# Constant multiplies on TensorE ahead of layer norms, a routing step and the turns of a graph layer

## What was changed

`fill(bank, n)` issues n multiplies of the unit matrix, read as f16, with 256 columns each, into a bank of PSUM whose content nobody reads. It is called ahead of the wait in each `transpose_tokens(n)`, with 80, 20, 25, 51 and 20 multiplies for the norms 0 to 4, ahead of the wait for the routing with 19, and in the first graph layer ahead of each turn's wait for the normalized probabilities with 3.

```diff
+FILLS = (80, 20, 25, 51, 20, 19)
...
+            ident16 = ident[:].bitcast(F16)
+
+            def fill(bank, n):
+
+                for _ in range(n):
+                    nc.tensor.matmul(bank[:, 0:2 * P], ident16[:, 0:P], ident16, start=True, stop=True)
+
...
-            def turn_probs(u, par):
+            def turn_probs(u, par, layer):
                 if not isinstance(u, int) or u:
                     pe.wait_ge(S["pt_ev"], u)
+                if layer == 0:
+                    fill(pt_bank, 3)
                 pe.wait_ge(S["norm_done"], u + 1)
                 for g in range(4):
                     mm = nc.tensor.transpose(pt_bank[:, P * g:P * (g + 1)], p_turn[:, par, g], ident[:])
...
-                    turn_probs(u, par)
+                    turn_probs(u, par, at(u))
...
             def transpose_tokens(n):
 
+                fill(ps_s[:, 0, 0], FILLS[n])
                 for h in range(2):
                     pe.wait_ge(S["hn_ready"], 2 * n + h + 1)
...
             small_product("route", wroute, 64)
+            fill(ps_s[:, 0, 0], FILLS[5])
             pe.wait_ge(S["route_ready"], 1)
```

## What the kernel has to compute

```python
x = x + _L0_xattn_ref(ctx_4096, _layernorm(x), W_lin1, b_lin1, W_lin2, b_lin2, W_conv1, W_conv2, W_conv3)
x = x + _L0_attn_ref(_layernorm(x), wq, wk, wv, wo)
x = x + _L0_ffn_ref(_layernorm(x), W_base, b_base, W_gate, W_thr, b_thr, A_w, B_w)
x = x + _L1_xattn_ref(_layernorm(x), ctx_4096, Wq, Wk, Wv, Wo)
x = x + _L1_attn_ref(_layernorm(x), wq, wk, wv, wo)
x = x + _L1_ffn_ref(_layernorm(x), router_weight, router_bias, expert_bias)

# the graph layer, for each point, k = 10 neighbours in 4 orders, heads of 64
qh = x.astype(float16).astype(float32).reshape(B * N, k, nheads, 64)
attn = softmax(einsum('bihd,bjhd->bhij', qh, qh) / 8)
out = einsum('bhij,bjhd->bihd', attn, qh).reshape(B * N, k, 512) @ W_lin.T + b_lin

# the last block
scores = softmax(flat @ router_weight.T + router_bias)
topk_w, topk_idx = top_k(scores, 8)
out = flat * topk_w.sum(-1, keepdims=True) + w_dense @ expert_bias
```

## Baseline

| what | value |
|---|---|
| time, median of 3 (range) | 1309.68 us (1305.51 to 1316.04) |
| the profiled execution's own time | 1312.93 us |
| its span | 1311.1 us |
| mean granted clock of TensorE | 0.947 |
| TensorE busy | 1088.5 us (83%) |
| VectorE busy | 942.1 us (72%) |
| ScalarE busy | 674.1 us (51%) |
| start to start, f16 multiplies of 128x512 at full clock (near 1100 us) | 0.216 us |
| first graph layer, first to last turn | 229 to about 505 us |
| idle ahead of the transposes behind norms 0 to 4 | 9.85, 3.23, 3.75, 6.52, 3.22 us |
| idle ahead of the transpose of the routing | 3.01 us |

### One profiled run, no edit

How to read it: one execution, slowest core, us unless ns; L and a number is a source line. 1 busy time by engine, 2 the same in 40 slices (tenths; PEclk the granted TensorE clock), 3 DMA queues, 4 the chain that set the end, 5 groups by cost and what they waited for, 6 DMA issues and landing times.

```text
span 1311.1 us, 58644 instructions
## 1 busy us (share of the span) xinstructions
PE 1088.5 (83%) x26129; PEld 766.1 (58%) x26129; DVE 942.1 (72%) x2016; ACT 674.1 (51%) x1289; POOL 458.7 (35%) x496
## 2 busy tenths in 40 slices
PE   3999978688777768888899597888899989789785
PEld 1444434566566656777787244468667764587333
DVE  4679791588786777887988584578678766777674
ACT  0353103356444545667677113347577775566661
POOL 0175632486368625863433195200011110000000
PEclk9999999799898999999999898889999999899897
DMA  9030220101010101020001464368500009698450
GB/s 378 5 129 1 86 76 4 42 15 41 1 49 16 40 4 48 18 57 16 0 0 41 176 233 182 129 242 311 219 1 2 2 1 354 246 333 333 166 193 16
DMA packets 22758, 137.88 MB, mean 105 GB/s; under 512 B 4784, under 2 KB 9776, under 8 KB 15488
## 3 DMA queue, kind: packets, MB, share of 16 engines
q1 hardware_dynamic: 17328, 127.58, 26.3%
q0 software_dynamic: 5328, 8.95, 2.0%
HBM read 130.72 MB, written 5.80 MB: 104 GB/s over the span
## 4 chain that ended last, share of the span: by engine, by line
PE 46%; DVE 20%; issue 11%; POOL 9%; ACT 7%; DMA 5%; DVEq 0%; POOLq 0%; ACTq 0%
PE ps_s L784 6%; DMA ring<-in_wstream 4%; DVE ring L1874 4%; POOL sorted_d L484 4%; PE ps_pt L794 3%; PE ps_s L1139 3%; POOL arena L519 3%; PE ps_pt L806 3%; PE ps_vh L1183 2%; PE ps_o L1183 2%; DVE arena L1696 2%; PE ps_pt L1169 2%; PE ps_vh L649 2%; DVE rsum L1800 2%; PE ps_o L649 2%
## 5 line engine op out<-in xcount | busy, mean ns | idle before, releaser
L1326 ACT ACTIVATE arena<-ps_s 128x512 f32<-128x512 f32 x264 | 152.9, 595 | 57.4 <-PE ps_s L784 56.1
L784 PE MATMUL ps_s<-wph,arena 64*30 64x64 f16 (+1 forms) x11264 | 165.3, 210 | 15.9 <-issue 15.0
L1874 DVE SCALAR_TENSOR_TENSOR ring<-ring,keysT 128x1024 f16<-128x1024 f32 x108 | 124.9, 1220 | 58.8 <-ACT keysT L1393 58.8
L784 PEld LDWEIGHTS ps_s<-wph,arena 64*30 64x30 f16 x11264 | 138.9, 95 | 46.8 <-issue 43.3
L484 POOL DMA_INDIRECT sorted_d<-arena,rowidx x128 | 128.1, 1001 | 33.5 <-issue 32.3
L519 POOL TENSOR_TENSOR arena<-ring 128x480 f16<-128x480 f32 (+1 forms) x88 | 91.2, 1059 | 88.8 <-DVE arena L1806 86.0
L1393 ACT ACTIVATE keysT<-ring 128x1024 f16<-128x1024 f32 x108 | 105.1, 1047 | 29.7 <-DMA ring<-in_wstream 29.7
L519 POOL TENSOR_TENSOR arena<-arena 128x480 f16<-128x480 f32 (+1 forms) x88 | 89.8, 1041 | 84.2 <-DVE arena L1806 78.8
L794 PE MATMUL ps_pt<-ident,arena 128*128 128x128 f32 x352 | 60.8, 299 | 42.8 <-DVE arena L1806 22.2
L1346 ACT COPY arena<-ps_pt 128x256 f32<-128x256 f32 (+1 forms) x88 | 42.2, 480 | 90.9 <-PE ps_pt L806 90.8
L1800 DVE TENSOR_REDUCE rsum<-arena 128x16 f32<-128x480 f32 x88 | 57.1, 648 | 40.4 <-ACT arena L1333 40.3
(11 more groups left out here) (415 smaller groups left out, 2674.6 us busy)
## 6 DMA issues: line engine op xcount, KB each, us to landing
ring<-in_wstream SPq DMA_DIRECT2D x50, 2048.0 KB, 8.2
ring<-in_wstream SPq DMA_DIRECT2D x4, 1024.0 KB, 7.6
arena<-keys_d POOLq DMA_DIRECT2D x2, 2048.0 KB, 9.3
arena<-feat_d SPq DMA_DIRECT2D x10, 256.0 KB, 3.8
ring<-feat_d SPq DMA_DIRECT2D x10, 256.0 KB, 5.5
vals<-in_wstream SPq DMA_DIRECT2D x1, 2048.0 KB, 18.7
arena<-in_wstream SPq DMA_DIRECT2D x1, 2048.0 KB, 24.6
sorted_d<-arena,rowidx POOLq DMA_INDIRECT x128, 2.2
```

The costliest lines, as they stand in the source:

```text
L784: mm = nc.tensor.matmul(bank[32 * qd:32 * qd + TROWS, jj * O:(jj + 1) * O], xt[q, par, k, TROWS * a:TROWS * (a + 1)], wph[layer][q, k, hl, :],
L1326: nc.scalar.activation(y_sb[:, u % 2, 512 * i:512 * i + 512], y_bank[i % 2], ACT.Copy, scale=1.0 / WSCALE)\
L1874: V.scalar_tensor_tensor(low[:, q], raw[:, q], WSCALE, high[:, q], ALU.mult, ALU.subtract)\
```

## Expected

The prediction took TensorE to bound the targeted places, holding the chain's next piece after each layer norm and running it slowly. 1309.7 - 13.6 (norms, last stage) - 2 (graph layer) gave 1294 us, range 1286 to 1304.

## Timing with the edit

The kernel needs nearly the same time, 0.48% less.

The changed kernel took 1306.05 us (median of 20 runs, 1301.09 to 1312.72) against 1312.13 us before (median of 20, 1305.51 to 1320.46): a ratio of 0.9952, interval 0.9936 to 0.9968, so 6.3 us less. The prediction was 1294 us, 16 us less than the 1309.68 us it started from (median of 3); the median of 20 puts the kernel before 2.4 us higher.

What follows compares the result with a forecast made beforehand.

Steps and rivals of the forecast that it cites:

- the term of the graph layer: First graph layer, three fills ahead of each turn: 4 us back from the clock, 2 lost by pushing the chain.
- TensorE runs at half clock behind each norm: After the norms and in the last stage: clock 0.50 to 0.56 of 2.4 GHz for 5.90, 5.90, 7.44 and 11.10 us.
- the fills fit into the waits and leave about 1 us: Ahead of norms and last transpose: fills of 2.1 to 8.6 us fit idle times of 3.0 to 9.85, delaying nothing.
- The term of 13.6 us for these six places: Behind the norms and in the last stage: column-bound busy time at half clock halves, 13.6 us back.
- the weight stream waits for a slot there and moves forward as TensorE does: Behind the norms: weight loads wait for a free slot (DMA share 0.01 in 866.00:871.90), so they move forward too.
- holding the clock in the graph layer is worth more than the fills cost: First graph layer: 7 us at stake at half clock; 4 us back against 2 lost to the fills.
- The way named to the other side: All 44 turns pushed by 0.3 us, clock falling anyway a little later: 1309.7 + 13 - 5 = 1318 us.

## Review

### Why the prediction was wrong

The change has two parts, and the prediction had one of them right in sign and near in size, the other with the wrong sign. The step that failed is the term of the graph layer: three fills ahead of each turn were to bring 2 us, and cost 3.5 us alone and about 6 in the changed kernel. Cause of the outcome: the fills ahead of the layer norms and the routing brought about 12 us, and the fills ahead of the turns took part of it back. With the turn fills taken out and the others kept, the kernel took 0.9906 of the time before (0.9881 to 0.9932, 12.3 us less); with the turn fills alone 1.0027 (1.0009 to 1.0044, 3.5 us more); with both, as changed, 0.9952 (6.3 us less). Of the 12 us between the forecast of 1294 us and the measured 1306.05, 2.4 are the start of the sum (1309.7 us, where 20 runs have 1312.13), 1.3 the norm and routing fills (13.6 us for 12.3) and 5.5 to 8 the turn fills.

- **That TensorE runs at half clock behind each norm, and that fills in the wait before prevent it: right.** The clock behind the first four norms went from between 0.50 and 0.56 to 1.00. The Trainium skill, "TensorE: Matmul & The Clock Gate", section "What's actually happening", has it that the slow clock is the default and activity releases it. By that rule these traces agree, with one reservation: with the same 25 fills the stretch behind the third norm was at 1.00 in one trace and at 0.59 and 0.71 in two others.
- **That the fills fit into the waits and leave about 1 us: right but for one norm.** They took 8.91, 2.35, 2.89, 5.73 and 2.35 us ahead of the five norms and 2.24 us ahead of the routing, and 1.01, 1.05, 1.96, 0.88, 1.04 and 0.94 us of waiting were left. The 1.96 us stand at the third norm, the one where the clock was lost in two traces of three.
- **The term of 13.6 us for these six places: right in kind and, within the noise, in size.** The timed kernel says 12.3 us (9 to 16), which holds it. It was 2, 2, 2.9, 3.3 and 3.4 us, stage by stage. Means over five traces without norm fills and two or three with them give 1.4, 1.7, 1.6, 1.7 and 3.8, together 10.2 us. Only two of them stand clear of the scatter: the stage behind the second norm (22.6 to 22.7 us without, 21.0 with) and the last one (18.2 to 18.9 without, 14.8 to 15.0 with). The others scatter by 2 to 6 us from trace to trace.
- **That the weight stream waits for a slot there and moves forward as TensorE does: not shown.** The prediction read this from a DMA share of 0.01 behind the third norm; behind the first and the fourth the same view of the kernel before has 0.61 and 0.34. In the trace of the change the first load behind the fourth norm was issued 3.1 us sooner, counted from the norm, but ten chunks later 0.3 us was left. That is one pair of traces, and over all of them this distance scatters from 71.4 to 77.7 us. The kernel that leaves out only that norm's 51 fills took 1.6 us more than the changed one, with intervals too wide to tell 0.5 from 3.3. How much of the 3.3 us the stream takes stays open.
- **The term of the graph layer, 4 us back and 2 lost, so 2 us gained: wrong, and the step that failed.** It was built on two turns: one with an idle time of 0.73 us, read as room for 0.32 us of fills, and one with 0.22 us, read as too short by 0.1. Both stand in the second of the two bodies of the program's loop, where the wait for the VectorE product is real. There the fills began at once and fitted in both: at the first turn 0.20 us of waiting was left, and the second started 0.07 us behind its product where it had started 0.14 behind it. What the term left out is the other half of the bodies, at the head of the loop. TensorE is idle for 0.71 to 0.77 us there too, and the profile puts it down to the VectorE product, but most of it is TensorE's own time between its last product and its next instruction. The fills wait for nothing and still begin 0.62 to 0.71 us after that product, so they come behind the gap; the turn, which had started 0.31 us behind the VectorE product, started 0.51 behind it. Six fills instead of three made it plain: 61.36 us for twelve steady bodies where none took 56.43 to 56.53, and 1.0068 (8.9 us) in all. In four later bodies at the head of the loop (the 32nd to the 38th) the turn started 1.1 us behind the product on average without fills and 1.4 with three, so there they add all of their length.
- **That holding the clock in the graph layer is worth more than the fills cost: wrong.** Three fills in every body did hold it. By the mean clock of all executions the kernel spent 137 us at half clock where it had spent 145, and with six 124. At the price that the prediction worked out, 7 us for 51 us at half clock, the first is worth some 1.2 us, an estimate. The kernel still took 3.5 us more, and 8.9 with six, so the push outweighs it in both.
- **Which control flow makes the gap** is argued from the program (the loop's branch and two conditional blocks stand there), not measured. One conditional block stands in the middle of the loop as well, where the next multiply followed at once, so a count of blocks doesn't explain it. Nor is the gap a fixed price: with six fills it was 0.38 to 0.67 us in the steady bodies. Loading of instructions at the jump back wasn't tested either. The Trainium skill, "Advanced Engine Details and Errata", section "Control Flow Timing", gives about 51 ns for a branch and about 108 ns for a compare and branch. By that, an estimate for three of the latter is 0.3 us, less than the 0.66 us of the trace.
- **The way named to the other side** was this push, at 0.3 us for every one of 44 turns, 13 us, with 5 us back from the clock. It came at 3.5 us in all. In the steady bodies it was about 0.1 us for each at the head of the loop (57.20 us for twelve bodies, six of them such, where none took 56.43 to 56.53) and none for the others.

What isn't settled: turn fills alone cost 3.5 us by time, while the change against the kernel without them is 0.9952 to 0.9906, about 6 us, from different comparisons; the traces show some 2 us (501.8 us on average over both layers with three, 499.9 without), of which the scatter of the second layer alone, 247.0 to 253.2 us, is several times as much. The three don't contradict each other. Which share lies in the odd bodies is shown in twelve steady bodies only: 57.20 us with fills in those alone, 55.86 in the others alone; by time the two kernels had 1.0020 and 1.0014, with 1.0000 inside both intervals.

### What to carry to other kernels

Fill a wait only where another engine's result really ends it: compare the end of the producer with the start of the consumer. Where that was 0.3 us here and not the usual 0.14, most of the idle time was the engine's own and the fill came on top of it; the length of the idle time, 0.72 and 0.73 us at a turn of each kind, didn't tell. And look at every kind of body that a loop has before adding up. A few long waits followed by work bound by TensorE repay fills well (3.8 us in the last stage here), while the many short ones in this loop, where three engines hand work on in a ring, did not, though the fills did hold the clock. Behind the fourth norm, where weights stream in, what the clock gives stayed open: 1.6 us by the timed kernels, 0.3 us at the first scores of the attention in one pair of traces.

### What the runs showed that was not expected

In the steady bodies at the head of the loop TensorE stood 0.62 to 0.71 us after its last product before multiplies that wait for nothing, while in the middle of the loop they followed at once. Fills in a loop can raise the mean clock and the time together: 0.9446 to 0.9481 and 3.5 us more with three at each turn, 0.9531 and 8.9 us more with six. And the granted clock isn't the same from run to run for the same instructions: the stretch from 225 to 512 us, in two kernels alike there, had 44.4 and 51.2 us at half clock, and 25 fills ahead of the third norm kept it whole in one trace of three.
